# A quantised feed-forward: convolution taps as diagonal matmuls, the two halves of neighbouring batches side by side, and rounding on ACT

## The diff under test

The stage is written anew as a pipeline of slots, one unit in each.

- All three taps become matmuls: ACT writes, once, a diagonal 128x128 f32 matrix for every tap of every unit, and TensorE accumulates three f32 matmuls of 512 columns over shifted views of the scaled unit. ACT's SiLU reads that sum from PSUM and adds the bias; the three passes on ACT and DVE for the taps go.
- ACT takes the magnitude in a pass of its own, and DVE folds it into the running maximum in one pass.
- A batch's second half (multiplying, rounding, contracting) runs three slots into the next batch's first half and beside it; the activations, scales and maxima are held twice.
- The product with the row scale moves from Pool to DVE. The rounding moves from DVE to ACT, in two passes: one adds 12582912 in f32, one subtracts it and writes bf16 into a ring of four.
- TensorE contracts unit by unit into all four row tiles.
- Building the diagonals and copying row scales and transposed inputs out of PSUM move from DVE to ACT. The weights of the second projection are quantised during the first slot.

```diff
+    LAG = 3
+    RING = 4
...
+        tap_diag = sb("tap_diag", [P, HC, 3, P], F32)
...
-        act_out = sb("act_out", [P, HC, S], F32)
-        peak = sb("peak", [P, S], F32)
-        amax2, inv2, sc2 = (sb(n, [P, TPB], F32) for n in ("amax2", "inv2", "sc2"))
+        act_out = sb("act_out", [P, 2, HC, S], F32)
+        sizes, peak = sb("sizes", [P, 2, S], F32), sb("peak", [P, 2, S], F32)
+        amax2, sc2 = sb("amax2", [P, TPB], F32), sb("sc2", [P, TPB], F32)
+        inv2 = sb("inv2", [P, 2, TPB], F32)
         diag2 = sb("diag2", [P, TPB, P], F32)
-        sc_bc = sb("sc_bc", [P, S], F32)
-        hq = sb("hq", [P, HC, S], BF16)
+        sc_bc = sb("sc_bc", [P, 2, S], F32)
+        hq = sb("hq", [P, RING, S], BF16)
+        h_ps = [pb(f"h_ps{i}", [P, S], F32) for i in range(2)]
+        cv_ps = [pb(f"cv_ps{i}", [P, S], F32) for i in range(2)]
...
+        misc_ps = pb("misc_ps", [P, TPB, P], F32)
+        y_ps = pb("y_ps", [P, TPB, D], F32)
...
+        def unit(b, c):
+
+            return b * HC + c
+
+        def quantised(b, par, c, lag):
+
+
+            return (b - 1, 1 - par, c - lag) if c >= lag else (b - 2, par, c - lag + HC)
 
...
-            def body(b, front):
-                if front:
-                    inv_std(b + 1)
-                pool.wait_ge(sc_ready, b + 1)
-                for c in range(HC):
-                    nc.gpsimd.tensor_tensor(act_out[:, c, :], act_out[:, c, :], sc_bc[:, :], ALU.mult).then_inc(u_done, 1)
-
-            with pool.Fori(0, B - 1) as b:
-                body(b, True)
-            body(B - 1, False)
+            with pool.Fori(0, B) as b:
+                inv_std(b)
+
+        def frames(engine, frame):
+
+            frame(-1, 1, range(HC))
+            frame(0, 0, range(HC))
+            frame(1, 1, range(HC))
+            with engine.Fori(0, (B - 4) // 2) as twice:
+                for k in range(2):
+                    frame(twice * 2 + 2 + k, k, range(HC))
+            frame(B - 2, 0, range(HC))
+            frame(B - 1, 1, range(HC))
+            frame(B, 0, range(HC))
+            frame(B + 1, 1, range(LAG + 2))
 
...
+            def project(b, par, c):
+                if c == 0:
+                    pe.wait_ge(xqT_ready, b + 1)
+                if not isinstance(b, int) or unit(b, c) >= 2:
+                    pe.wait_ge(h_scaled, unit(b, c) - 1).then_inc(apart_pe, 1)
+                if isinstance(b, int) and unit(b, c) == 0:
+                    pe.wait_ge(w_ready, 1)
+                for k in range(DC):
+                    last = nc.tensor.matmul(h_ps[c % 2][:, :], w1_q[:, k, c * P:(c + 1) * P], xqT[:, par, k, :],
+                                            start=k == 0, stop=k == DC - 1)
+                last.then_inc(h_done, 1)
+
+            def convolve(b, c):
+                if isinstance(b, int) and unit(b, c) == 0:
+                    pe.wait_ge(tap_diags, 1)
+                pe.wait_ge(h_scaled, unit(b, c) + 1).then_inc(apart_pe, 1)
+                if not isinstance(b, int) or unit(b, c) >= 2:
+                    pe.wait_ge(silu_done, unit(b, c) - 1)
+                for k in range(3):
+                    last = nc.tensor.matmul(cv_ps[c % 2][:, :], tap_diag[:, c, k, :], hs[:, c % 2, k:k + S],
+                                            start=k == 0, stop=k == 2)
+                last.then_inc(conv_done, 1)
 
...
+                pe.wait_ge(diag_ready, bn + 1)
+                if not isinstance(bn, int) or bn >= 2:
+                    pe.wait_ge(sc_ready, bn - 1)
+                nc.tensor.matmul(misc_ps[:, :, :], ones[:, :], diag[:, :, :], start=True, stop=True).then_inc(inv_done, 1)
+
+            def peaks(bn, par):
+                pe.wait_ge(folded, (bn + 1) * HC)
+                if not isinstance(bn, int) or bn < B - 1:
+                    pe.wait_ge(inv_ready, bn + 2)
                 for t in range(TPB):
-                    last = nc.tensor.matmul(bc_ps[:, t * P:(t + 1) * P], ones[:, :], diag[:, t, :], start=True, stop=True)
-                last.then_inc(bc_done, 1)
-
-            rows_in(0)
-            pe.wait_ge(w_ready, 1)
-
-            def body(b, front):
-                par = b % 2
-                pe.wait_ge(bc_ready, b + 1)
-                pe.wait_ge(xqT_ready, b + 1)
-                for c in range(HC):
-                    if c >= 2:
-                        pe.wait_ge(h_scaled, b * HC + c - 1)
-                    for k in range(DC):
-                        last = nc.tensor.matmul(h_ps[c % 2][:, :], w1_q[:, k, c * P:(c + 1) * P],
-                                                xqT[:, bass.ds(par, 1), k, :], start=k == 0, stop=k == DC - 1)
-                    last.then_inc(h_done, 1)
-                if front:
-                    rows_in(b + 1)
-                pe.wait_ge(peak_step, (b + 1) * HC * 2)
+                    last = nc.tensor.transpose(misc_ps[:, t, :], peak[:, par, t * P:(t + 1) * P], ident[:, :])
+                last.then_inc(peak_turned, 1)
+
+            def scales(bn):
+                pe.wait_ge(diag2_ready, bn + 1)
+                nc.tensor.matmul(misc_ps[:, :, :], ones[:, :], diag2[:, :, :], start=True, stop=True).then_inc(sc_done, 1)
+
+            def contract(b, c):
+                if c == 0 and (not isinstance(b, int) or b >= 1):
+                    pe.wait_ge(y_read, b * TPB)
+                pe.wait_ge(hq_ready, unit(b, c) + 1).then_inc(apart_pe, 1)
                 for t in range(TPB):
-                    last = nc.tensor.transpose(peak_ps[:, t, :], peak[:, t * P:(t + 1) * P], ident[:, :])
-                last.then_inc(peak_done, 1)
-                pe.wait_ge(diag_ready, b + 1)
-                for t in range(TPB):
-                    last = nc.tensor.matmul(peak_ps[:, t, :], ones[:, :], diag2[:, t, :], start=True, stop=True)
-                last.then_inc(sc_done, 1)
-                pe.wait_ge(hq_ready, (b + 1) * HC)
-                for t in range(TPB):
-                    if t >= 2:
-                        pe.wait_ge(y_read, b * TPB + t - 1)
-                    for c in range(HC):
-                        last = nc.tensor.matmul(y_ps[t % 2][:, 0:D], hq[:, c, t * P:(t + 1) * P], w2_q[:, c, :],
-                                                start=c == 0, stop=c == HC - 1)
-                    last.then_inc(y_done, 1)
-
-            with pe.Fori(0, B - 1) as b:
-                body(b, True)
-            body(B - 1, False)
+
+                    last = nc.tensor.matmul(y_ps[:, t, :], hq[:, c % RING, t * P:(t + 1) * P], w2_q[:, c, :],
+                                            start=c == 0 and t % 2 == 0, stop=c == HC - 1 and t % 2 == 1)
+                last.then_inc(y_done, 1)
+
...
+            def frame(b, par, slots):
+                for c in slots:
+                    after = (b, par, c + 1) if c < HC - 1 else (b + 1, 1 - par, 0)
+                    if exists(after[0]) and c < HC - 1:
+                        project(*after)
+                    if exists(b):
+                        convolve(b, c)
+                    if c == 1 and exists(b - 1):
+                        peaks(b - 1, 1 - par)
+                    if c == 2 and exists(b - 1):
+                        scales(b - 1)
+                    if c == 6 and exists(b + 1):
+                        rows_in(b + 1)
+                    if c == HC - 1 and exists(after[0]):
+                        project(*after)
+                    bq, _, cq = quantised(b, par, c, LAG + 1)
+                    if exists(bq):
+                        contract(bq, cq)
+
...
+            def scale(b, par, c):
+                if c == 0:
+                    dve.wait_ge(inv_ready, b + 1)
+                dve.wait_ge(h_done, unit(b, c) + 1).then_inc(apart_dve, 1)
+                if not isinstance(b, int) or unit(b, c) >= 2:
+                    dve.wait_ge(conv_done, unit(b, c) - 1)
+                nc.vector.tensor_tensor(hs[:, c % 2, 1:S + 1], h_ps[c % 2][:, :], inv_bc[:, par, :], ALU.mult).then_inc(h_scaled, 1)
+
+            def fold(b, par, c):
+                dve.wait_ge(size_done, unit(b, c) + 1).then_inc(apart_dve, 1)
+                if c:
+                    dve.wait_ge(folded, unit(b, c))
+                nc.vector.tensor_tensor(peak[:, par, :], sizes[:, c % 2, :],
+                                        peak[:, par, :] if c else sizes[:, 0, :], ALU.max).then_inc(folded, 1)
+
+            def batch_scales(bn, par):
+                dve.wait_ge(peak_turned, bn + 1)
+                k = bn * 2
+                nc.vector.tensor_reduce(amax2[:, :], misc_ps[:, :, :], axis=AX.X, op=ALU.max, apply_absolute_value=True).then_inc(sc_step, 1)
                 dve.wait_ge(sc_step, k + 1)
                 nc.vector.tensor_scalar(amax2[:, :], amax2[:, :], 1e-5, 1.0 / 127.0, ALU.max, ALU.mult).then_inc(sc_step, 1)
                 dve.wait_ge(sc_step, k + 2)
-                nc.vector.reciprocal(sc2[:, :], amax2[:, :]).then_inc(sc_step, 1)
```

(227 more changed lines are left out.)

61 lines of the change are left out of this document (6 added, 55 removed).

## The program it belongs to

```python
    def _L0_ffn_ref(x, w1, conv_w, conv_b, w2):
        import jax, jax.numpy as jnp
        import numpy as np
        B, S, D_MODEL, D_HIDDEN = (4, 512, 256, 1024)

        def act_quant(x):
            scale = 127.0 / jnp.clip(jnp.max(jnp.abs(x), axis=-1, keepdims=True), 1e-05)
            return jnp.clip(jnp.round(x * scale), -128, 127) / scale

        def weight_quant(w):
            scale = 1.0 / jnp.clip(jnp.mean(jnp.abs(w)), 1e-05)
            return jnp.clip(jnp.round(w * scale), -1, 1) / scale

        def bit_linear(x, w):
            xq = x + jax.lax.stop_gradient(act_quant(x) - x)
            wq = w + jax.lax.stop_gradient(weight_quant(w) - w)
            return jnp.einsum('bsd,hd->bsh', xq, wq)

        def depthwise_conv1d(x_bcl, w, b):
            y = jax.lax.conv_general_dilated(x_bcl, w, window_strides=(1,), padding=[(1, 1)], dimension_numbers=('NCH', 'OIH', 'NCH'), feature_group_count=x_bcl.shape[1])
            return y + b[None, :, None]
        h = bit_linear(x, w1)
        h = depthwise_conv1d(h.transpose(0, 2, 1), conv_w, conv_b)
        h = h.transpose(0, 2, 1)
        h = jax.nn.silu(h)
        return bit_linear(h, w2)
...
    x = x + _L0_ffn_ref(_layernorm(x, axis=-1), L0_ffn_w1, L0_ffn_conv_w, L0_ffn_conv_b, L0_ffn_w2)
```

## Where the time went without the edit

| what | value |
|---|---|
| median of 3 runs | 4882.21 us (4876.68 to 4883.94) |
| the profiled execution, its own time | 4872.73 us |
| its span in the trace | 4871.0 us |
| TensorE matmul busy | 3348.9 us (69%) |
| DVE busy | 2907.6 us (60%) |
| ACT busy | 1703.0 us (35%) |
| Pool busy | 1222.8 us (25%) |
| mean granted TensorE clock | 0.828 of full speed |

### Profiler output for the unedited kernel

How to read it: one execution, slowest core, us unless ns; L and a number is a source line. 1 busy time by engine, 2 the same in 40 slices (tenths; PEclk the granted TensorE clock), 3 DMA queues, 4 the chain that set the end, 5 groups by cost and what they waited for, 6 DMA issues and landing times. The chain is left out here.

```text
span 4871.0 us, 66698 instructions
## 1 busy us (share of the span) xinstructions
PE 3348.9 (69%) x17607; PEld 1668.2 (34%) x17733; DVE 2907.6 (60%) x7895; ACT 1703.0 (35%) x2353; POOL 1222.8 (25%) x1257
## 2 busy tenths in 40 slices
PE   3999995222347777776976777777228999962598
PEld 1343432111112222223653444444113434332365
DVE  2665665888648888895224555555736666635711
ACT  0454553222114433443214555455104545530011
POOL 3443320111254443410103222221023121100032
PEclk7999997555668888898997888888559999985599
DMA  4635420000154343511027888887033425211043
GB/s 114 115 76 95 84 53 18 0 0 0 43 115 100 79 91 82 100 30 41 0 37 205 229 224 229 227 236 229 26 63 68 64 52 81 40 57 39 18 101 72
DMA packets 198783, 430.23 MB, mean 88 GB/s; under 512 B 25392, under 2 KB 77456, under 8 KB 193696
## 3 DMA queue, kind: packets, MB, share of 16 engines
q1 hardware_dynamic: 192288, 417.74, 37.1%
q0 software_dynamic: 6144, 8.39, 1.0%
HBM read 265.38 MB, written 134.22 MB: 82 GB/s over the span
## 5 line engine op out<-in xcount | busy, mean ns | idle before, releaser
L420 DVE CUSTOM_DVE_ANT_0 A_sums<-A_p_ps,A_bias 128x512 bf16<-128x512 f32 x1536 | 1006.5, 687 | 559.4 <-PE A_p_ps L267 537.1
L493 ACT ACTIVATE A_probs<-A_p_ps 128x1024 f32<-128x1024 f32 x512 | 523.4, 1024 | 543.9 <-PE A_p_ps L285 542.4
L267 PE MATMUL A_p_ps<-A_k_stack,A_q_stack 96*128 96x512 bf16 x1536 | 535.2, 398 | 206.0 <-DVE A_nmax L420 190.9
L281 PE MATMUL A_p_ps<-A_q_stack,A_k_stack 99*128 99x512 bf16 x1536 | 473.1, 390 | 3.4 <-DMA A_q_stack<-A_m_row 2.2
L295 PE MATMUL A_oT_ps<-A_probs,A_v_aug 128*17 128x512 f32 x3072 | 428.9, 632 | 6.4 <-ACT A_probs L493 4.3
L493 ACT ACTIVATE A_probs<-A_probs 128x1024 f32<-128x1024 f32 x256 | 270.6, 1057 | 429.5 <-DVE A_probs L435 429.0
L1070 DVE CUSTOM_DVE_ANT_0 A_scores<-A_qk_ps,A_rel_in 128x384 f32<-128x384 f32 (+3 forms) x512 | 233.1, 487 | 214.8 <-PE A_qk_ps L955 126.5
L267 PEld LDWEIGHTS A_p_ps<-A_k_stack,A_q_stack 96*128 96x128 bf16 x1536 | 139.1, 99 | 625.6 <-DVE A_nmax L420 527.2
L978 PE MATMUL A_t_ps<-ident,A_scores 128*128 128x128 f32 x1280 | 226.8, 317 | 140.6 <-DVE A_probsT L1060 130.3
L435 DVE TENSOR_TENSOR A_probs<-A_p_ps,A_biasT 128x1024 f32<-128x1024 f32 x256 | 311.7, 1219 | 2.6 <-PE A_p_ps L281 2.5
L285 PE MATMUL A_p_ps<-A_biasT,ident_bf 128*128 128x512 bf16 x906 | 280.9, 380 | 7.0 <-issue 0.4
(11 more groups left out here) (343 smaller groups left out, 5591.8 us busy)
## 6 DMA issues: line engine op xcount, KB each, us to landing
A_parts_dram<-A_parts SPq DMA_DIRECT2D x48, 768.0 KB, 4.2
A_k_stack<-A_parts_dram SPq DMA_DIRECT2D x144, 256.0 KB, 9.9
A_q_stack<-A_parts_dram SPq DMA_DIRECT2D x144, 256.0 KB, 9.6
A_rel_dram<-A_rel_out SPq DMA_DIRECT2D x64, 512.0 KB, 4.5
A_rel_in<-A_rel_dram SPq DMA_DIRECT2D x64, 512.0 KB
A_rel_dram<-A_rel_out SPq DMA_DIRECT2D x64, 384.0 KB, 3.4
A_rel_in<-A_rel_dram SPq DMA_DIRECT2D x64, 384.0 KB, 4.3
A_ctxT<-in_ctxT SPq DMA_DIRECT2D x32, 512.0 KB, 11.8
```

The source lines that it names most:

```text
L267: nc.tensor.matmul(p1_ps[i % 2][:, :], q_stack[0:KS, a_par, j * GH + i, t * P:(t + 1) * P], k_stack[0:KS, a_par, j * GH + i, :], start=Tru ...
L281: last = nc.tensor.matmul(p2_ps[half][:, i % 2, :], k_stack[:, par, j * GH + i, kb * P:(kb + 1) * P], q_stack[:, par, j * GH + i, :], star ...
L420: nc.vector.tensor_tensor_reduce(out=sums[:, i % NX, :], in0=p1_ps[i % 2][:, :], in1=bias[:, (par + over) % NB, t, :], scale=-1.0, scalar= ...
L493: nc.scalar.activation(dst, src, ACT.Exp).then_inc(exp_done, 1)
```

## Forecast, written ahead of the run

TensorE was taken to bound the quantised feed-forward: 31.3 us of work plus 4 to 5 of waits, 36 us per batch; saving 25.6 x 8 = 205 us, less about 15 for the drain, 190: 4692 us, 8 in 10 within 4655 to 4750.

## Measured

The kernel now needs 4.4% less time.

| | before | after |
|---|---|---|
| median | 4882.42 us (4 runs, 4876.68 to 4883.94) | 4666.17 us (4 runs, 4665.30 to 4673.96) |
| ratio, 95% interval | 1 | 0.9561 (0.955 to 0.9573) |
| span of the profiled execution | 4871.0 us | 4663.6 us |
| stage of the quantised feed-forward, in the trace | 519.4 us (785.0 to 1304.4) | 307.6 us (785.8 to 1093.4) |

The change took 216 us off, 4.4%. The stage itself, from its first instruction to the first of the next, lost 211.8 us; the part of the kernel behind it took 3570.2 us where it had taken 3566.6.

A forecast was written before the change was run, and what follows sets the result against it.

The forecast's parts named there:

- TensorE becomes the bound, 31.3 us of matmuls per batch: Quantised feed-forward: eight units at 3.54 us make 28.3 us, row transposes and broadcasts add 3, so TensorE needs 31.3 us.
- The clock rises, 0.9 or more: TensorE in the quantised feed-forward: clock, 0.56 when a third busy and 0.97 when nine tenths busy, expected about 0.9 or more.
- The feared case: Quantised feed-forward: full TensorE stays near 0.5, 61 us of matmuls plus 4 of waits per batch, about 4925 us; slower 0.03.
- No table reload for the absolute value: ACT in the quantised feed-forward: a reload would add some 20 us per batch to its 25, still saving over 100 us.
- DVE 26.5 us and ACT 25 us per batch: Quantised feed-forward: DVE three 0.68 us passes per unit plus some 10 us; ACT four of about 0.63 plus 5 us.
- the norms and outputs, put at 10 us: DVE in the quantised feed-forward: some 10 us per batch of norms and outputs, within its 26.5 us.
- 4 to 5 us of waits per batch, 36 us: Quantised feed-forward: DVE's and ACT's extra work bunches in the first six slots, adding 4 to 5 us: 36 us per batch.
- The drain gives back 15 us: End of the quantised feed-forward: draining the last batch gives back about 15 us of the 205 us saved.

## Looking back

### Why the prediction was nearly right, and where it was off

The main cause of the 216 us: before, each batch ran a DVE-bound half and then a second half in which TensorE waited, 61.6 us per batch; now the two halves of neighbouring batches run side by side and the taps are on TensorE, which is busy 31.06 of 34 us at a granted clock of 1.00, 33.9 us per batch. Putting the halves in series again cost 100 us, putting the taps back on ACT and DVE 63 us, and with both undone the kernel took 4807.81 us, 72 less than before: these 72 belong to the rest of the change (the moves between engines, the contraction unit by unit, the earlier start), and the other 142 to overlap and taps together.

- *TensorE becomes the bound, 31.3 us of matmuls per batch.* Right: 31.06. Leaving out two of three tap matmuls, which lightens TensorE and nothing else, shortened the kernel by 30 us; taking ACT's rounding off it left the time where it was (4666.48 for 4666.17).
- *The clock rises, 0.9 or more.* Right, and early in the stage. At the start of the stage the six records of the first unit's taps took 4.74 us and those of the next 2.74 us, with TensorE busy nearly without a gap since the first projection. In the middle of the stage the granted clock was 1.00. The feared case, a full TensorE at the 1.2 GHz level, did not occur in the pipeline; where TensorE idled more the granted clock was near the low level, 0.53 with the taps back on ACT and DVE.
- *No table reload for the absolute value.* Right: the stage has one table load of 1.283 us where it had sixteen. By the Trainium skill, ScalarE: Activation LUTs, section "Table sets: the hidden batching unit", copy, identity and abs are in every set; the trace agrees with its one load for 64 magnitudes, 64 SiLUs and 128 rounding passes, and with the middle tap's identity pass back on ACT there was one load too. The kernel before had two loads in each of its eight batches, one ahead of the identity passes and one ahead of the SiLUs.
- *DVE 26.5 us and ACT 25 us per batch.* Slightly high: 23.7 and 24.0. On DVE the three passes per unit are 16.4 of it, so the norms and outputs, put at 10 us, took about 7.3.
- *4 to 5 us of waits per batch, 36 us.* This is the term that was mis-sized: TensorE idled 2.9 us of a 34 us batch, and the batch took 33.9. Over eight batches that is 17 of the 26 us by which the saving was underestimated (190 forecast, 216 measured). DVE's and ACT's extra work in the first six slots, for which these waits were added, did not hold TensorE up: its one long wait, 2.27 us, is for the single output tile. That two buffers of each kind let it run on is argued; no run took one away.
- *The drain gives back 15 us.* Off in both directions. From its first projection to its end the stage took 484.0 us before, 8.8 less than eight batches of 61.6, and 285.5 us after, 14.3 more than eight of 33.9, so the end gives back 23; but the first projection comes 22.1 us after the start of the stage instead of 35.4, since the first norm is done while the weights load and the second weights are quantised later. That gains 13: net 10, which is 5 of the 26 us. The last 4 lie between the trace, where the stage lost 211.8 us, and the medians, 216 apart.

So the mechanism held, and the miss lies in the waits and the two ends of the pipeline.

What makes up the 72 us was not separated by runs, but the traces show where they arise. The stage took 519.4 us before and 454.9 us (783.7 to 1238.6) with the overlap and the matmul taps both undone (the trace is of the slowest run of that kernel, 4821.1 us). Of the 64.5 us between them, 17 are the earlier start: the first projection came 18.4 us after the start of the stage instead of 35.4. The other 47 are nearly all in the shorter batches, 53.7 us on the mean for 60.2. One batch of the kernel before, and one with both undone, from the copy of the scale to the next batch's first projection (timelines: start, us, engine, line, operation):

```profile
925.93 0.69 DVE L1602 COPY B_sc_bc<-B_peak_ps 128x512 f32<-128x512 f32 x1 [2.17 <-PE B_peak_ps L1478]
...
928.00 10.20 DVE L1605 TENSOR_SCALAR B_hq<-B_act_out 128x512 bf16<-128x512 f32 x8 [1.38 <-POOL B_act_out L1434]
...
938.25 5.73 PE L1485 MATMUL B_y_ps<-B_w_q,B_hq 128*128 128x256 bf16 x32 [12.37 <-DVE B_hq L1605]
...
944.03 0.81 PE L1467 MATMUL B_h_ps<-B_xqT,B_w_q 128*128 x3
```

```profile
900.76 0.60 ACT L1703 ACTIVATE B_sc_bc<-B_misc_ps 128x512 f32<-128x512 f32 x1 [2.26 <-PE B_misc_ps L1504]
...
912.14 0.63 ACT L1722 ACTIVATE B_hq<-B_act_out 128x512 bf16<-128x512 f32 x1 [0.40 <-ACT B_act_out L1718]
...
912.92 1.01 PE L1512 MATMUL B_y_ps<-B_w_q,B_hq 128*128 128x256 bf16 x4 [0.54 <-ACT B_hq L1722]
...
914.15 1.48 PE L1477 MATMUL B_h_ps<-B_xqT,B_w_q 128*128 128x512 bf16 x3 [0.22 <-issue]
```

Products and rounding end 12.3 us after the start of the copy before and 12.0 us with both undone: moving the product to DVE and the rounding to ACT gains almost nothing by itself. From there to the next projection it is 5.8 us and 1.4 us. Before, all contractions stood behind the last rounding; when they follow unit by unit, only the last is left. These 4.4 us are the largest part of the 6.7 us by which this batch is shorter (61.6 to 54.9); the first half, 43.5 and 41.5 us, gives 2.0.

### What to carry to other kernels

Where a stage alternates between a half that one engine binds and a half in which others bind, software-pipelining across batches can be worth more than making either half cheaper: here 100 us against 63 for the taps. Work can be given to an idle engine in a costly form (three f32 matmuls with diagonals for three passes on ACT and DVE), and it pays more where the overlap keeps that engine full: 63 us with the overlap and 42 without. In the window from 860 to 928 us the granted clock was 0.97 with overlap and matmul taps, 0.83 with the halves in series, 0.53 with the taps on ACT and DVE and 0.50 with neither; a pair of projection matmuls took 1.01 us in the last of these and 0.59 us in the first. Once the bound has moved, moving passes between the other engines buys nothing (4666.48 us for 4666.17). Of TensorE's 2.9 us of waits in a batch, 2.27 are for the single output tile; no run gave it a second one.

### What the runs showed of the hardware that was not expected

DVE's rounding pass of 128x512, the source view of that line in the kernel before and in the variant that rounds on DVE without any Pool product beside it (minimum, median and maximum in ns, first and last start in us):

```profile
L1605 DVE TENSOR_SCALAR B_hq<-B_act_out x64: 414/1478/1482, 866.2 to 1297.3; 128x512 bf16<-128x512 f32 x64
```

```profile
L1618 DVE TENSOR_SCALAR B_hq<-B_act_out x64: 415/417/430, 849.8 to 1083.6; 128x512 bf16<-128x512 f32 x64
```

The same pass takes 1478 ns (median) while Pool multiplies and 417 ns alone. The kernel before shows both prices too: in one batch, the seventh pass (936.38 us, beside Pool's last product from 936.14 to 937.58) took 1479 ns, and the eighth, with Pool done, 414. By the Trainium skill, SBUF — State Buffer, section "Who interferes with whom", some of DVE's instructions contend with GpSimd (Pool) for a shared pair of ports, and whoever issues second blocks until the other is done. The trace fits this: Pool issued first (936.14 for 936.38), and the pass ended 0.28 us after the product; 1478 ns is about the length of one product (1437 ns, median). The records do not tell waiting from working. The slow passes cost the batch little, though: each lay beside the next product, for which the next pass had to wait anyway, and the eight passes ended at 938.20 us, 0.62 us after Pool's last product (926.70 + 10.88 = 937.58). What the old second half paid for was Pool's pace of 1.36 us per unit; on DVE the product takes 684 ns.

The end of the stage costs a little in the next one. In the drain (1071 to 1093 us) the granted clock was 0.55, and around the change of stage 0.50 (1093 to 1103 us), where it had been 0.69 at the same place of the kernel before (1304 to 1314 us), whose stage ended on a burst of 32 contractions. The next stage's first eight records of 512 columns took 7.5 us instead of 5.7; another group of its first projections took 5.0 us instead of 5.8, so that some 1 us was lost.
